# A two-layer graph and attention block on one core: picked queries in four strips, context rows as whole products, and moved work in opening, loop and drain

## The chip, the cores and the metric

The kernel runs on one core of one Trainium2 chip. The metric is the device time of one execution in microseconds (us). Three executions of the kernel before gave 1781.16, 1780.7 and 1781.44 us; their median is 1781.16 us.

## What is computed

The input x holds 128 graphs of 64 nodes with 384 features; `adj` is a 0/1 matrix per graph. Two layers run one after the other, each with a layer norm ahead of it and a residual sum behind it. Cut to what matters:

```python
# layer 1, per graph, on x normalised
att   = (x @ W1.T + b1) @ (x @ W2.T + b2).T / 28
dia   = softmax(where(adj == 0, -1e9, att)); prior = softmax(where(adj == 0, -1e9, 6 * adj))
g1    = softmax(where(adj == 0, -1e9, dia * prior)) @ x @ W3.T + b3
g2    = softmax(where(adj == 1, -1e9, att)) @ g1 @ W4.T + b4
x     = x + g1 + g2
# layer 2, per graph, on x normalised (called hidden)
normed = ln(hidden) * g1 + b1;  scores = sigmoid(normed @ Wr + br)
idx    = the 10 nodes of the 64 with the lowest score
attn   = multi_head_attention(normed, 12 heads of 32; queries only of idx matter) @ Wo + bo
mix    = (normed + scores * pooled) @ Wm + bm
h      = hidden + where(node in idx, attn, mix)
x      = x + h + gelu(ln(h) @ Wf1 + bf1) @ Wf2 + bf2
```

## The kernel before

**Tiling.** The 8192 node rows are cut into 16 groups of 512 rows: 8 graphs, held as 4 tiles t of 128 rows, each with two graphs. Features are 3 chunks c of 128. All eight PSUM banks are given out by hand, and the order on each engine is written out by hand: every engine has its own function with the same skeleton (`opening`, `both`, `drain`, then the MLP), and semaphores link them.

**Stages.** `opening` folds the weights (W2 W1, W4 W3, biases) and runs the graph layer of groups 0 and 1. Then `both(a, b, nxt, far)` stands once, runs 12 times in a hardware loop, and stands once more: in it group b is in the attention layer, group a = b+1 ends its graph layer, group nxt = b+2 begins it, and x of group far is loaded. `drain(a, b)` takes the last two groups (a = 15, b = 14) to their end, with a second set of PSUM banks called `final` for a; there the MLP's weights are split and the first MLP group is begun. The MLP is a second pass over the 16 groups: 12 slices m of the hidden width each, with `up` (9 products into bank 4 or 5), a gelu on ScalarE, `split_hidden` on VectorE and `down` (12 products). In the first MLP group `UP_AHEAD` says how many `up` stand in the drain already.

**Precision.** Most big products are made as three products of high and low parts (`split`, L1420): a high part by ScalarE's copy, a low part by VectorE's subtraction. The others are plain fp32; one of those is two instructions in the trace.

**Names that the change touches.**
- `xt(g)`: TensorE transposes the normalised rows `xn` of a group into banks 3, 1, 0; `xt_take` on ScalarE copies them twice (`XT`, `xt_f`); `xt_lo` on VectorE makes the low part. `queries_t` (L1420, `xt,wa`) needs all three.
- `twice_mapped(g, ts)` is x by W4 W3 for tile t (`w43t`), taken by `v43_take`; `once_mapped` is x by W3 (`w3t`), taken by `v3_take`.
- `fn_t` transposes the attention blocks `FN`, `fn_take` copies them; `nf` multiplies them, `nf_take` copies the result; `x1_rows` (L1515) is the graph layer's last product, `x1_take` its copy on VectorE.
- `keys` is K for the whole group; `gather` picks the 10 nodes of each graph as rows, `gather_t` transposes them to `selT`: per tile 32 columns, of which 20 (`PICKS`, two graphs of 10) are used.
- `picked_queries` (L1577): for each of 3 output chunks m and 3 input chunks c one product with 128 columns of WQ, 80 moving columns. `queries` on VectorE (L1168) writes them into `q_blk` for `attn_logits` (L1588).
- `probable_rows(g, c)` (L1611): probabilities by rows of `nh`, into two banks per c; `u_rows_take` copies each of them to U. Banks repeat, so c = 1 waits for one copy of c = 0, and c = 2 for one copy of c = 1.
- `contexts` (L1622): U by WV in strips of 32 columns, one head each, four side by side in the array; `ctx_take` copies the result to `ctxT`.
- `context_rows` (L1640): `ctxT` by WO, for each c and t one product with 20 columns, landing 32 partitions apart. `scatter` (L1648) puts the rows back, `merge` on VectorE (L1199) sums them into h.
- `by_feature` (L1772) in the opening: a weight by a bias column, 9 products with one moving column.
- In the drain `turned_high` and `turned_low` split the normalised h of the first MLP group, `up` needs the low parts, and `down` of the first group waits for the last `merge`.

The waits that matter here, in `probable_rows` and in `down`:

```python
if c == 1:
    pe.wait_ge(q["u_rows_taken"], g * 6 + 1)
if c == 2:
    pe.wait_ge(q["u_rows_taken"], g * 6 + 3)
...
if first and k == 0:
    pe.wait_ge(h_ready, G * T)
```

Of the kernel before, what the change touches and what calls it, by code (L numbers as in the profile page):

```python
# [26 lines left out]
P = 128  # L27
B, L, D = 128, 64, 384
C = D // P
# [3 lines left out]
T = 4  # L33
# [41 lines left out]
def program(nc, x, adj, gW1, gb1, gW2, gb2, gW3, gb3, gW4, gb4, g1, b1, g2, b2, Wr, br, Wq, bq, Wk, bk,  # L75
# [12 lines left out]
    with ExitStack() as ctx:  # L88
# [44 lines left out]
        ctxT = sb("ctxT", [P, C, GB * K])  # L133
# [147 lines left out]
        W2_AHEAD, UP_AHEAD = 6, 3  # L281
# [107 lines left out]

        def mlp_scalar(act):  # L390
            def group(g, odd, first, last, second=False):
                for m in range(FC):
                    act.wait_ge(mlp["h_mm"], g * FC + m + 1)

                    if not first or m >= R3:
                        act.wait_ge(mlp["h_lo"], g * FC + m - R3 + 1)
                    nc.scalar.activation(hid_f[:, m % R3, :], bank[4 + m % 2][:, :], ACT.Gelu,  # L397
                                         bias=hb[:, m:m + 1]).then_inc(mlp["gelu_done"], 1)
                    if not last and TURN_AT <= m < TURN_AT + C:
                        turned_high(act, g + 1, 1 - odd, m - TURN_AT)  # L400
# [80 lines left out]
        with ExitStack() as c1:  # L481
# [55 lines left out]
            with nc.Block() as block:  # L537
# [113 lines left out]
                def _(act):  # L651

                    def xt_take(g):

                        for c in range(C):
                            act.wait_ge(q["xt_mm"], g * 3 + c + 1)
                            nc.scalar.copy(XT[0][:, c, 0:GT], bank[XT_BANK[c]][:, :]).then_inc(q["xt_hi"], 1)  # L657
                            nc.scalar.copy(xt_f[:, c, :], bank[XT_BANK[c]][:, :]).then_inc(q["xt_taken"], 1)  # L658
                        act.wait_ge(q["xt_hi"], g * 3 + C)
# [103 lines left out]
                    def ctx_take(g, w=usual):  # L763
                        act.wait_ge(q["ctx_mm"], g + 1)
                        nc.scalar.copy(ctxT[:, :, :], w.bank[CTX_BANK][:, 0:C * GB * K].rearrange("p (c n) -> p c n", c=C))\
                            .then_inc(q["ctx_taken"], 1)

                    def both(a, b, nxt, far):
# [18 lines left out]
                        if a is not None:  # L787
                            nf_take(a)
                        if nxt is not None:
                            xt_take(nxt)  # L790
                        if b is not None:
                            k_take(b, (2,))
                            sel_rows_take(b)
# [29 lines left out]
                    def drain(a, b):  # L823
# [6 lines left out]
                        z_exp(b)  # L830
                        fn_take(a)
                        k_take(b, (0,))
# [55 lines left out]
                    def opening():  # L888
# [9 lines left out]
                        high(W43T, "w43_mm", "w43_hi", 4)  # L898
                        act.wait_ge(q["small_loaded"], SMALL)
# [994 lines left out]
```

## Time and profile before

| | us |
|---|---|
| median of three runs | 1781.16 |
| the profiled execution | 1778.11 |
| its span, first to last instruction | 1776.3 |
| TensorE busy in the span | 1753.3 |
| VectorE busy | 1133.7 |
| ScalarE busy | 653.8 |

The rows further down come from two views. The view of stretches gives for each stretch, in this order: its length, then for TensorE (PE), its weight loads (PEld), VectorE (DVE), ScalarE (ACT) and GpSimd (POOL) the busy time with the number of instructions in brackets, then the granted TensorE clock (1.00 is full speed), the share of time in which the DMA engines were busy, and GB/s. The timeline gives for each piece of work its start in the span, its length in us, engine, line, operation, the tiles (written<-read), the shapes and the number of instructions; in square brackets stands the idle time of that engine just before, and who ended it. Matmuls overlap, and their ends are modelled: the distance from one start to the next is what a piece costs TensorE. Instructions of one kind that follow each other are one row.

### The profile page before, as it was taken

The page shows a single profiled execution, that of the slowest core. Times are in us where ns is not written, and L with a number is a line of the kernel's source. Part 1 is how long each engine was busy: PE and PEld are TensorE (multiplying, and loading weights), DVE is VectorE, ACT ScalarE, POOL GpSimd, SP SyncE. Part 2 cuts the span into 40 slices and gives each one's busy share as a digit, 9 for nine tenths or more (in the row PEclk, how much of TensorE's full clock was granted, in tenths as well). Part 3 has the DMA queues.
Part 4 walks back from the last instruction along what each step waited for, and adds up shares of the span by engine and source line. Part 5 has one row for each costly group of instructions (what it writes and reads, how often), then busy time and mean ns, then how long its engine had stood idle before and what let it go on. Part 6 is the DMA issues. An engine that isn't in the chain of part 4 may idle for free.

```text
span 1776.3 us, 34355 instructions
## 1 busy us (share of the span) xinstructions
PE 1753.3 (99%) x13401; PEld 1496.4 (84%) x13401; DVE 1133.7 (64%) x2742; ACT 653.8 (37%) x1271; POOL 70.3 (4%) x68
## 2 busy tenths in 40 slices
PE   8999999999999999999998999999999999999999
PEld 7787887878878788787767999899999999899998
DVE  5788878778777787777786454445445445444443
ACT  3554544445444454444453222222222222122221
POOL 2000000000000000000000000000000000000000
PEclk9999999999999999999999999999999999999999
DMA  6111111101111011111321101111110111111100
GB/s 173 40 40 37 39 56 38 56 35 38 56 38 56 35 38 56 38 56 36 125 73 54 54 19 47 42 53 53 53 53 23 47 35 53 53 53 53 39 33 18
DMA packets 66839, 88.84 MB, mean 50 GB/s; under 512 B 12066, under 2 KB 66340, under 8 KB 66788
## 3 DMA queue, kind: packets, MB, share of 16 engines
q1 hardware_dynamic: 64880, 87.63, 14.7%
q8 instruction: 36, 0.59, 0.1%
q0 software_dynamic: 560, 0.29, 0.1%
q10 hardware_dynamic: 1348, 0.21, 0.1%
q14 instruction: 15, 0.12, 0.0%
HBM read 50.37 MB, written 37.75 MB: 50 GB/s over the span
## 4 chain that ended last, share of the span: by engine, by line
PE 93%; ACT 4%; DVE 2%; issue 1%; POOL 0%; DVEq 0%; ACTq 0%; POOLq 0%
PE bank L1420 28%; PE bank L461 23%; PE bank L319 23%; PE bank L1611 3%; PE bank L1515 2%; PE bank L1640 2%; PE bank L1588 2%; PE bank L1577 2%; PE bank L1472 1%; PE bank L1622 1%; ACT xt_f L658 1%; PE bank L307 1%; PE bank L1528 1%; ACT xt L657 1%; ACT kT L730 1%; PE bank L1648 1%
## 5 line engine op out<-in xcount | busy, mean ns | idle before, releaser
L461 PE MATMUL bank<-w2s,hid 128*128 128x384 f32 x2304 | 436.9, 337 | 0.0
L461 PEld LDWEIGHTS bank<-w2s,hid 128*128 128x128 f32 x2304 | 404.5, 188 | 13.4 <-issue 0.2
L397 ACT ACTIVATE kT<-bank,hb 128x512 f32<-128x512 f32 x192 | 132.1, 689 | 627.1 <-PE bank L319 627.1
L332 DVE CAST hid<-kT 128x512 fp32r<-128x512 f32 x192 | 82.0, 427 | 414.1 <-ACT kT L397 414.1
L319 PE MATMUL bank<-nht,w1s 128*128 128x512 f32 x864 | 216.4, 395 | 2.1 <-DVE nht L298 2.1
L319 PEld LDWEIGHTS bank<-nht,w1s 128*128 128x128 f32 x864 | 160.6, 188 | 32.6 <-DVE nht L298 2.3
L319 PE MATMUL bank<-wk,w1s 128*128 128x512 f32 x576 | 149.5, 394 | 0.0
L334 DVE TENSOR_TENSOR hid<-kT,hid 128x512 fp32r<-128x512 f32 x192 | 133.0, 693 | 6.6
L319 PEld LDWEIGHTS bank<-wk,w1s 128*128 128x128 f32 x576 | 106.6, 187 | 17.5
L1420 PE MATMUL bank<-w3t,xt 128*128 128x384 f32 x576 | 116.6, 347 | 0.0
L1420 PEld LDWEIGHTS bank<-w3t,xt 128*128 128x128 f32 x576 | 98.1, 188 | 18.3 <-issue 16.5
L1420 PE MATMUL bank<-w43t,xt 128*128 128x386 f32 x576 | 112.8, 345 | 0.0
L1420 PE MATMUL bank<-nht,wk 128*128 128x512 f32 x432 | 111.2, 401 | 0.0
L1420 PE MATMUL bank<-xt,wa 128*128 128x512 f32 x432 | 107.3, 399 | 0.0
L1420 PE MATMUL bank<-wmr,nht 128*128 128x386 f32 x576 | 104.9, 339 | 0.0
L1420 PEld LDWEIGHTS bank<-wmr,nht 128*128 128x128 f32 x576 | 101.8, 188 | 0.4
L1420 PEld LDWEIGHTS bank<-w43t,xt 128*128 128x128 f32 x576 | 99.3, 188 | 3.4
L1420 PEld LDWEIGHTS bank<-xt,wa 128*128 128x128 f32 x432 | 78.9, 188 | 17.8 <-issue 0.5
L1420 PEld LDWEIGHTS bank<-nht,wk 128*128 128x128 f32 x432 | 78.5, 188 | 16.3 <-issue 0.6
L319 PE MATMUL bank<-wmr,w1s 128*128 128x512 f32 x288 | 82.8, 396 | 0.0
L665 ACT ACTIVATE v_sb<-bank,cols 128x512 f32<-128x512 f32 x48 | 33.1, 689 | 128.4 <-PE bank L1420 128.4
L319 PEld LDWEIGHTS bank<-wmr,w1s 128*128 128x128 f32 x288 | 54.0, 187 | 13.1
(288 smaller groups left out, 2355.0 us busy)
## 6 DMA issues: line engine op xcount, KB each, us to landing
x_in<-in_x SPq DMA_DIRECT2D x16, 768.0 KB, 4.7
x_scratch<-x SPq DMA_DIRECT2D x16, 768.0 KB, 3.5
x<-x_scratch SPq DMA_DIRECT2D x16, 768.0 KB, 6.1
h_scratch<-y_sb SPq DMA_DIRECT2D x15, 768.0 KB, 3.5
hid<-h_scratch SPq DMA_DIRECT2D x15, 768.0 KB, 4.5
out<-y_sb SPq DMA_DIRECT2D x15, 768.0 KB, 3.6
w_raw<-in_L_ffn_W SPq DMA_DIRECT2D x3, 768.0 KB, 9.0
w_raw<-in_L_ffn_W SPq DMA_DIRECT2D x4, 576.0 KB, 12.3
```

Of the source, the lines that this page charges most:

```text
L319: mm = nc.tensor.matmul(bank[4 + m % 2][:, :], W1S[a][:, c, m * P:(m + 1) * P], NT2B[odd][b][c], start=(c == 0 and i == 0), stop=(c == C - ...
L332: nc.vector.tensor_copy(HID[0][:, m % R3, :], hid_f[:, m % R3, :]).then_inc(mlp["h_hi"], 1)
L334: nc.vector.tensor_tensor(HID[1][:, m % R3, :], hid_f[:, m % R3, :], HID[0][:, m % R3, :], ALU.subtract)\
L397: nc.scalar.activation(hid_f[:, m % R3, :], bank[4 + m % 2][:, :], ACT.Gelu, bias=hb[:, m:m + 1]).then_inc(mlp["gelu_done"], 1)
L461: mm = nc.tensor.matmul(bank[t][:, 0:D], HID[a][:, k % R3, ts], W2S[b][:, k, :], start=(k == 0 and i == 0), stop=(k == FC - 1 and i == 2))
L665: nc.scalar.activation(t_f[:, m, :], bank[T_BANK[m]][:, :], ACT.Identity, bias=cT[:, m:m + 1]).then_inc(q["t_taken"], 1)
L1420: mm = nc.tensor.matmul(out, lhs[a][c], rhs[b][c], start=(c == 0 and i == 0), stop=(c == C - 1 and i == 2))
L1515: mm = nc.tensor.matmul(bank[X1_BANK[t]][parts(i), 0:D], TNF[:, t, i * L:(i + 1) * L], SV[:, t, i, :], start=True, stop=True)
L1577: mm = nc.tensor.matmul(w.bank[Q_BANK][:, m * GB * K:(m + 1) * GB * K], WQ[:, c, tile(m)], selT[:, c, :, 0:PICKS], start=(c == 0), stop=(c ...
L1588: mm = nc.tensor.matmul(w.bank[LG_BANK][f * S:f * S + HQ * K, b * L:(b + 1) * L], q_blk[:, b, of:of + HQ * K], w.kT[:, at:at + L], start=( ...
L1611: mm = nc.tensor.matmul(w.bank[U_BANK[2 * c + i]][:, t * H * K:(t + 1) * H * K], w.nh[r, t, tile(c)], pT[r, t, :, 0:HQ * K], start=True, s ...
L1640: mm = nc.tensor.matmul(w.bank[POOL_BANK][t * S:t * S + PICKS, 0:D], ctxT[:, c, t * PICKS:(t + 1) * PICKS], WO[:, c, :], start=False, stop ...
```

## The change

- `picked_queries` and `by_feature`: instead of 9 products with 128 weight columns, 36 with 32 columns, four side by side, as `contexts` has them.
- `ctxT` holds 32 columns per tile instead of 20, the 12 between cleared once at the start; so `context_rows` is 3 products with 128 columns instead of 12 with 20.
- Opening: W4 W3 before the transposes of group 0's x; two of group 1's three x transposes before `fn_t(0)`; ScalarE's `v_weights` later, with a wait for it on VectorE before `nh_rows(0)`; the key weights' waits behind `t_take`.
- Loop (`both`): `xt(nxt)` before the third keys, `nf` after them; the second `probable_rows` directly behind the first, then three `twice_mapped` in a row. ScalarE follows.
- Drain: the first keys before `spread` and `fn_t`; four `up` instead of three, each one place earlier, none behind `scatter`; the first two gelus among ScalarE's copies; on VectorE two of the three low parts before the logits and the first `split_hidden` before `row_take`.

TensorE in the opening, from the last small bias products (L1803, L1817) to the first queries (`xt,wa`); `cst,xn` are the transposes of x, `w4t,raw_w` is W4 W3. First before, then after:

```order
L1772 MATMUL bank<-cols,raw_w 128x1 x9
L1803 MATMUL bank<-cols,b_bc 128x1 x3
L1447 MATMUL bank<-cst,xn 128x128 x12
L1812 MATMUL bank<-w4t,raw_w 128x384 x9
L1817 MATMUL bank<-w4t,b_bc 128x384 x3
L1818 MATMUL bank<-gnn_rows,kT 128x384
L1420 MATMUL bank<-xt,wa 128x512 x27
```

```order
L1786 MATMUL bank<-cols,raw_w 32x1 x36
L1817 MATMUL bank<-cols,b_bc 128x1 x3
L1825 MATMUL bank<-w4t,raw_w 128x384 x9
L1458 MATMUL bank<-cst,xn 128x128 x12
L1831 MATMUL bank<-w4t,b_bc 128x384 x3
L1832 MATMUL bank<-gnn_rows,kT 128x384
L1431 MATMUL bank<-xt,wa 128x512 x27
```

The transposes of x moved behind W4 W3; the bias products now stand between them and the first queries, and the 9 one-column products are 36.

TensorE in the loop body, from the picked queries (`selT,wq`) to the third set of probable rows; `pT,nh` are the probable rows, `w43t,xt` the twice mapped tiles. First before, then after:

```order
L1577 MATMUL bank<-selT,wq 128x80 x9
L1420 MATMUL bank<-xt,wa 128x512 x9
L1588 MATMUL bank<-kT,q_blk 30x64 x48
L1420 MATMUL bank<-xt,wa 128x512 x18
L1595 MATMUL bank<-cst,kT 128x128 x4
L1420 MATMUL bank<-w43t,xt 128x386 x9
L1611 MATMUL bank<-pT,nh 128x120 x8
L1420 MATMUL bank<-w43t,xt 128x386 x9
L1611 MATMUL bank<-pT,nh 128x120 x8
L1420 MATMUL bank<-w43t,xt 128x386 x18
L1611 MATMUL bank<-pT,nh 128x120 x8
```

```order
L1590 MATMUL bank<-selT,wq 32x80 x36
L1431 MATMUL bank<-xt,wa 128x512 x9
L1602 MATMUL bank<-kT,q_blk 30x64 x48
L1431 MATMUL bank<-xt,wa 128x512 x18
L1609 MATMUL bank<-cst,kT 128x128 x4
L1431 MATMUL bank<-w43t,xt 128x386 x9
L1625 MATMUL bank<-pT,nh 128x120 x16
L1431 MATMUL bank<-w43t,xt 128x386 x27
L1625 MATMUL bank<-pT,nh 128x120 x8
```

Two sets of probable rows now stand together (x16), and three mapped tiles (x27).

TensorE at the end of the drain, from the first up-projection (`nht,w1s`) to the first down-projections (`w2s,hid`); `wo,ctxT` are the context rows, `SV,scatT` the scatter. First before, then after:

```order
L319 MATMUL bank<-nht,w1s 128x512 x9
L1595 MATMUL bank<-cst,SV 128x128 x4
L1611 MATMUL bank<-pT,SV 128x120 x24
L319 MATMUL bank<-nht,w1s 128x512 x9
L1622 MATMUL bank<-U,wv 32x80 x36
L1640 MATMUL bank<-wo,ctxT 20x384 x12
L1648 MATMUL bank<-SV,scatT 128x384 x4
L319 MATMUL bank<-nht,w1s 128x512 x9
L461 MATMUL bank<-w2s,hid 128x384 x24
L319 MATMUL bank<-nht,w1s 128x512 x9
```

```order
L319 MATMUL bank<-nht,w1s 128x512 x9
L1609 MATMUL bank<-cst,SV 128x128 x4
L319 MATMUL bank<-nht,w1s 128x512 x9
L1625 MATMUL bank<-pT,SV 128x120 x24
L319 MATMUL bank<-nht,w1s 128x512 x9
L1636 MATMUL bank<-U,wv 32x80 x36
L319 MATMUL bank<-nht,w1s 128x512 x9
L1653 MATMUL bank<-wo,ctxT 128x384 x3
L1661 MATMUL bank<-SV,scatT 128x384 x4
L465 MATMUL bank<-w2s,hid 128x384 x36
```

Each up-projection moved one place ahead, and the scatter is followed at once by the down-projections.

The diff, cut to its core:

```diff
-        ctxT = sb("ctxT", [P, C, GB * K])
+        ctxT = sb("ctxT", [P, C, T, S])
...
-        W2_AHEAD, UP_AHEAD = 6, 3
+        W2_AHEAD, UP_AHEAD, GELU_AHEAD = 6, 4, 2
...
                     def both(a, b, nxt, far):
...
+                        if nxt is not None:
+                            xt_take(nxt)
+                        if b is not None:
+                            k_take(b, (2,))
                         if a is not None:
                             nf_take(a)
...
                             u_rows_take(b, 0)
-                        if nxt is not None:
-                            v43_take(nxt, (1,))
-                        if b is not None:
                             u_rows_take(b, 1)
                         if nxt is not None:
-                            v43_take(nxt, (2, 3))
+                            v43_take(nxt, (1, 2, 3))
...
                         pt_take(a, final)
+                        gelu(act, 0, 0, True)
                         for c in range(C):
                             u_rows_take(a, c, final)
+                        gelu(act, 0, 1, True)
                         ctx_take(a, final)
...
                         exp_product(0)
-                        v_weights()
+                        xt_take(1, (0,))
                         fn_take(0)
                         nf_take(0)
-                        xt_take(1)
+                        xt_take(1, (1, 2))
+                        v_weights()
...
                         unrouted(a, final)
+                        for c in range(2):
+                            turned_low(dve, 0, 0, c)
                         logits(a, final)
-                        for c in range(C):
-                            turned_low(dve, 0, 0, c)
+                        turned_low(dve, 0, 0, 2)
                         probabilities(a, final)
                         for m in range(W2_AHEAD):
                             w2_low(dve, m)
+                        dve.wait_ge(q["u_rows_mm"], G * 3)
+                        split_hidden(dve, 0, 0, True)
                         row_take(a, final)
-                        split_hidden(dve, 0, 0, True)
                         merge(a, final)
...
                         both_scales(0)
+                        dve.wait_ge(q["wv_ready"], C)
                         nh_rows(0)
...
                         for m in range(C):
                             for c in range(C):
-                                mm = nc.tensor.matmul(w.bank[Q_BANK][:, m * GB * K:(m + 1) * GB * K], WQ[:, c, tile(m)],
-                                                      selT[:, c, :, 0:PICKS], start=(c == 0), stop=(c == C - 1))
+                                for j in range(HC):
+                                    h = m * HC + j
+                                    mm = nc.tensor.matmul(w.bank[Q_BANK][j * DH:(j + 1) * DH, m * GB * K:(m + 1) * GB * K],
+                                                          WQ[:, c, h * DH:(h + 1) * DH], selT[:, c, :, 0:PICKS],
+                                                          start=(c == 0), stop=(c == C - 1))
...
                         for c in range(C):
-                            for t in range(T):
-                                mm = nc.tensor.matmul(w.bank[POOL_BANK][t * S:t * S + PICKS, 0:D], ctxT[:, c, t * PICKS:(t + 1) * PICKS], WO[:, c, :],
-                                                      start=False, stop=(c == C - 1), skip_group_check=True)
+                            mm = nc.tensor.matmul(w.bank[POOL_BANK][:, 0:D], ctxT[:, c, :, :], WO[:, c, :],
+                                                  start=False, stop=(c == C - 1), skip_group_check=True)
...
                         mixed(b, range(T))
+                        keys(b, (0,))
+                        spread(b)
                         fn_t(a)
-                        spread(b)
-                        keys(b, (0,))
                         keys(b, (1,), late=lambda: nf_inputs(a))
...
                         fn_t(0)
                         nf_inputs(0)
                         nf(0)
-                        xt(1)
+                        xt(1, cs=(2,))
```

## Rows read from the trace of the kernel before

**Rows 1.** View of stretches: opening, loop, drain, MLP

```profile
0.00:91.00 91.00, 84.85 (x530) 69.16 (x531) 59.48 (x171) 39.58 (x87) 16.11 (x24) 0.94 0.36 104
91.00:869.00 778.00, 776.39 (x7867) 631.50 (x7865) 619.24 (x1669) 383.19 (x827) 36.16 (x27) 1.00 0.13 43
869.00:956.00 87.00, 74.85 (x828) 57.52 (x827) 64.58 (x168) 42.48 (x79) 2.65 (x2) 1.00 0.29 101
956.00:1776.30 820.30, 817.26 (x4182) 738.27 (x4180) 390.44 (x737) 188.54 (x280) 15.36 (x15) 1.00 0.13 45
```

**Rows 2.** Timeline of TensorE, one loop group

```profile
358.00 1.62 PE L1472 MATMUL bank<-xt_f,v_sb 128*64 128x64 f32 x48
359.55 1.45 PE L1622 MATMUL bank<-U,wv 128*32 128x80 f32 x72
360.93 1.84 PE L1420 MATMUL bank<-w3t,xt 128*128 128x384 f32 x9
...
362.81 2.13 PE L1640 MATMUL bank<-wo,ctxT 128*20 128x384 f32 x24
...
392.61 2.23 PE L1577 MATMUL bank<-selT,wq 128*128 128x80 f32 x18
394.64 2.33 PE L1420 MATMUL bank<-xt,wa 128*128 128x512 f32 x9
```

**Rows 3.** Timeline of TensorE, the same group, twice mapped tiles

```profile
350.66 1.86 PE L1420 MATMUL bank<-w43t,xt 128*128 128x386 f32 x9
...
353.54 3.45 PE L1420 MATMUL bank<-w43t,xt 128*128 128x386 f32 x18
```

**Rows 4.** Timeline of TensorE, drain, first two sets of probable rows

```profile
940.38 1.16 PE L1611 MATMUL bank<-pT,SV 64*128 64x120 f32 x16 [0.77 <-ACT pT L748]
942.18 1.16 PE L1611 MATMUL bank<-pT,SV 64*128 64x120 f32 x16 [0.65 <-ACT U L761]
```

**Rows 5.** Timeline of VectorE, the same loop group, query block

```profile
394.88 1.66 DVE L1168 TENSOR_TENSOR q_blk<-bank,cols 32x240 f32<-32x240 f32 x4 [0.67 <-PE bank L1577]
```

**Rows 6.** Timeline of ScalarE, the same loop group, copies of nf

```profile
384.35 0.74 ACT L706 COPY TNF<-bank 64x256 f32<-64x256 f32 x2
```

**Rows 7.** Timeline of TensorE, opening, up to the first queries

```profile
17.88 2.07 PE L1772 MATMUL bank<-cols,raw_w 128*128 128x1 f32 x18
...
23.95 2.79 PE L1447 MATMUL bank<-cst,xn 128*128 128x128 f32 x12 [2.90 <-DVE xn L974]
26.54 6.12 PE L1812 MATMUL bank<-w4t,raw_w 128*128 128x384 f32 x18
...
35.36 6.46 PE L1420 MATMUL bank<-xt,wa 128*128 128x512 f32 x27
```

**Rows 8.** Timeline of VectorE, opening, first step of the attention logits

```profile
49.76 0.42 DVE L1018 TENSOR_TENSOR att_sb<-bank,small 128x256 f32<-128x256 f32 x1 [2.89 <-PE bank L1472]
```

**Rows 9.** View of stretches, opening

```profile
20.00:26.00 6.00, 3.10 (x16) 3.04 (x16) 2.64 (x13) 0.92 (x2) 1.04 (x1) 0.50 0.81 295
26.00:28.00 2.00, 2.00 (x9) 1.47 (x8) 1.39 (x2) 2.00 (x6) 0.00 (x0) 0.79 0.00 0
```

**Rows 10.** Timeline of TensorE, opening, blocks and graph products of group 0

```profile
62.23 0.66 PE L1490 MATMUL bank<-cst,FN 128*128 128x128 f32 x4 [0.95 <-DVE FN L1061]
63.56 0.68 PE L1503 MATMUL bank<-TNF,FN 64*64 64x64 f32 x16 [0.68 <-ACT TNF L699]
...
66.78 3.28 PE L1515 MATMUL bank<-SV,TNF 128*64 128x384 f32 x16
```

**Rows 11.** Timeline of VectorE, drain, graph rows and last merge

```profile
888.30 2.42 DVE L1070 TENSOR_TENSOR x<-bank,y_last 128x384 f32<-128x384 f32 x4 [1.03 <-PE bank L1515]
...
953.13 1.95 DVE L1199 TENSOR_TENSOR y_last<-bank,y_last 128x384 f32<-128x384 f32 x4
```

**Rows 12.** Timeline of TensorE, drain, first up-projection and context rows

```profile
936.19 2.37 PE L319 MATMUL bank<-nht,w1s 128*128 128x512 f32 x9 [2.12 <-DVE nht L298]
...
949.30 2.13 PE L1640 MATMUL bank<-wo,ctxT 128*20 128x384 f32 x24 [0.48 <-ACT ctxT L765]
```

More of the change, by code:

```diff
@@ L388, in mlp_gpsimd, with gelu @@
             mlp_groups(pool, group)
+        def gelu(act, g, m, first):
+            act.wait_ge(mlp["h_mm"], g * FC + m + 1)
+            if not first or m >= R3:
+                act.wait_ge(mlp["h_lo"], g * FC + m - R3 + 1)
+            nc.scalar.activation(hid_f[:, m % R3, :], bank[4 + m % 2][:, :], ACT.Gelu,
+                                 bias=hb[:, m:m + 1]).then_inc(mlp["gelu_done"], 1)
         def mlp_scalar(act):
@@ L392, in group @@
                 for m in range(FC):
[L393 to L398, printed above, removed]
+                    if not first or m >= GELU_AHEAD:
+                        gelu(act, g, m, first)
                     if not last and TURN_AT <= m < TURN_AT + C:
@@ L658, in xt_take @@
                             nc.scalar.copy(xt_f[:, c, :], bank[XT_BANK[c]][:, :]).then_inc(q["xt_taken"], 1)
+                        if C - 1 not in cs:
+                            return
                         act.wait_ge(q["xt_hi"], g * 3 + C)
@@ L934, in _ @@
                     nc.vector.memset(pool_w[:, :, :], 0.0)
+                    nc.vector.memset(ctxT[:, :, :, PICKS:S], 0.0)
                     nc.vector.memset(q_blk[:, :, :], 0.0).then_inc(q["ones_set"], 1)
@@ L1435, in strip, with xt @@
                         return slice(t * S, (t + 1) * S)
-                    def xt(g, first=False):
+                    def xt(g, first=False, cs=range(C)):
                         pe.wait_ge(q["xn_ready"], g * T + T)
-                        for c in range(C):
+                        for c in cs:
                             if not first and c < 2:
@@ L1665, in both @@
                         if b is not None:
-                            keys(b, (1,), late=lambda: nf_inputs(a))
+                            keys(b, (1,))
+                        if nxt is not None:
+                            xt(nxt)
+                        if b is not None:
+                            keys(b, (2,), late=lambda: nf_inputs(a))
                         elif a is not None:
@@ L1771, in by_feature @@
                             for c in range(C):
-                                mm = nc.tensor.matmul(into[:, at + m:at + m + 1], lhsT[:, c, tile(m)], rhs[:, c:c + 1],
-                                                      start=(c == 0), stop=(c == C - 1))
+                                for j in range(HC):
+                                    h = m * HC + j
+                                    mm = nc.tensor.matmul(into[j * DH:(j + 1) * DH, at + m:at + m + 1], lhsT[:, c, h * DH:(h + 1) * DH],
+                                                          rhs[:, c:c + 1], start=(c == 0), stop=(c == C - 1))
                         return mm
```

30 lines of the change are left out of this document (13 added, 17 removed).

## The prediction

> **What bounds the kernel now.** I began with the busy times by stage [rows 1]. TensorE is busy 776.4 of 778.0 us in the loop over groups (91 to 869 us) and 817.3 of 820.3 in the MLP (956 us on). The reader is to see two kinds of place. In loop and MLP an edit is worth just what it takes from TensorE's own queue, or adds to it as a wait. Only in the opening (0 to 91 us, 6.2 us idle) and the drain (869 to 956 us, 12.2 us idle) can an edit of the order win idle time. Next I read TensorE's timeline for one loop group [rows 2, 3], and asked of each moved product who releases it and what that engine does just then. The loop body for a group stands 14 times (12 turns and two copies written out), so 0.1 us per group is 1.4 us. All sums are made against the profiled execution (1778.11 us, of which 1776.3 is span); the median of the three runs is 3.05 us above it, and I take the same difference off the median.
>
> **The loop, per group.**
> Picked queries: 9 full products (18 instructions) start at 392.61 and the next work at 394.64, so they cost 2.03 us [rows 2]. The changed form, 36 products of 32 columns of weights by 80 columns, four strips side by side, is already in the kernel: the contexts, 72 instructions from 359.55 to 360.93, 1.38 us, also between a 64-column product and a full one. Gain 0.65. That four strips may read the same moving columns is shown by the old context rows: 24 instructions of 384 columns in four strips take 2.13 us [rows 2], no longer than about six would alone.
> By the Trainium skill ("TensorE: Matmul & The Clock Gate", section "Wait — 56ns, not 53.3ns?") the starts of small matmuls never come closer than about 25 ns, by which 72 would take 1.80 us (an estimate) and the gain be 0.23. The trace disagrees: 1.38 us for 72 is 19 ns, and the measurement decides.
> Is the gain passed on? The next consumer is VectorE's query block (1.66 us), which stood 0.67 us waiting for the picked queries [rows 5]. That is just the 0.65 by which they come sooner, so VectorE keeps up with nothing to spare. All 0.65 is taken.
> Context rows: 12 strip products are 2.13 us [rows 2]. Six instructions of the new form are a third of the opening's 18 for W4 W3, 6.12 us [rows 7], so 2.04. Gain 0.09. Copying with gaps is the same number of elements.
> Probable rows: the second set now stands directly behind the first, where nine mapping products stood between. It waits until ScalarE has copied the first half of the first set (`u_rows_taken` in `probable_rows`). The drain already has this pattern: one set starts at 940.38, the next at 942.18; of these 1.80 us 0.65 is a wait for ScalarE's U [rows 4], a little more from start to start. In the loop ScalarE first copies a mapped tile, which ends about when the products end; I take 0.73. Cost 0.73.
> In return three mapping tiles run in a row: 9 instructions alone are 1.86, 18 in a row 3.45 [rows 3], so each further nine is 1.59 and one break less is worth between 0 and 0.27; I take 0.18.
> Transposing x for the next group moves ahead of the third keys, and `nf` behind them. TensorE's total is the same, but ScalarE's two `nf` copies (0.74) [rows 6] now end just before its copy of the gathered rows, which the next transposes wait for. Between 0 and 0.74; since ScalarE starts on x some 0.7 sooner, I take 0.10.
> Sum: -0.65 - 0.09 + 0.73 - 0.18 + 0.10 = -0.09, so -1.3 us for 14 groups. The edit that costs and the edit that gains nearly cancel. The bounds of the small terms give about -6 to +6 us.
>
> **The opening.** TensorE waited 2.90 us for the normalised rows before transposing x (23.95) [rows 7]. W4 W3 does not need them and now goes first, so the wait goes. `by_feature` in strips: 2.07 us [rows 7] becomes at most 1.45, the contexts' busy time [rows 2]; twice, but the first time TensorE then waits for the low part of W2 W1 anyway. Gain 0.6. What is late next: the first queries need ScalarE's copies of x, which now start after W4 W3; the bias products lie between as cover, by my count just enough. VectorE must start the attention logits 3.5 sooner, behind the second group's x load; it stood idle 2.89 us before them [rows 8] and the load moves about 1 us, so about 0.4 is spare. The granted clock was 0.50 from 20 to 26 us and 0.79 in the two after [rows 9], thus 1.2 GHz for some 2.9 us after work had resumed at 23.95, 1.45 lost. The one-column products that come before the drop remain, so I let the same loss remain, now on W4 W3. Gain 3.5, between 2.0 (more time at 1.2 GHz) and 5.0 (none).
> Later TensorE waits 0.95 for the attention blocks and 0.68 for their transposed copy [rows 10]. Two of the three x transposes now fill the first wait; the second remains. `v_weights` goes off ScalarE's way; VectorE's new wait for it (ahead of `nh_rows(0)`, with the second group's logits and x rows queued behind it) stands some 14 us after ScalarE has done it. Gain 0.95, between 0.3 and 2.2 (if the x copies come so early that the graph products follow at once).
> Opening: -4.4 us. The cleared gap of `ctxT` is one small VectorE memset while TensorE warms up: nothing.
>
> **The drain.** `keys(0)` now fills TensorE's wait for the blocks, and the graph products come sooner; but VectorE had waited only 1.03 for them [rows 11] and is then held by its picks, so all behind it (normalised rows, query blocks, logits) moves by 1.03. The picked queries' gain vanishes there into the wait for these rows. With the context rows -1.1.
> In the last group two of three low parts go ahead of the logits, and the first up-projection's wait of 2.12 [rows 12] becomes two shorter ones (third low part, probabilities); from VectorE's order I get 0.3 sooner. The second up-projection covers the wait for pT (0.77) [rows 4], the fourth the wait for ctxT (0.48) [rows 12]. But the scatter is then last, with no up-projection (2.37 us) [rows 12] behind it, and the first down-projection waits for the merge of 1.95 us [rows 11], which was covered. -0.3 - 0.77 - 0.48 + 1.95 = +0.4. The fourth up-projection was only moved here, it is no cost. The gelus stand between ScalarE's copies, where it was free.
> Drain: -0.7, between -2.5 and +1.7 (third low part and merge both in full, or 1.2 GHz for a while after the merge).
>
> **Sum.** -1.3 - 4.4 - 0.7 = -6.4 us: span 1769.9, its execution 1771.7, and off the median 1774.8.
>
> **Rivals.**
> *The wait eats more.* If the copy of the first probable rows slips a further 0.25 us because ScalarE is still at the mapped tile, the loop is +0.16 per group and the total -2.9: 1778.3, no change. For it: ScalarE has three copies there; against: they are short, and end as the products do.
> *The loop gains.* If the break saved (0.27) and an earlier x hide a further 0.4 per group, -5.6 more: 1769.2. For it: the transposes behind the gathered rows have some wait to lose; against: the order does not move those rows forward.
> *Strips do not run at the contexts' pace* (slower). Place: the picked queries, 14 times. The attention's 64-column products take 1.55 us for 48 instructions (358.00 to 359.55) [rows 2], 32 ns each; at that 72 cost 2.33, a loss of 0.30 instead of a gain of 0.65. Then 14 x 0.95 = 13.3 more, total +6.9: 1788.1. It turns the sign from 0.46 us per group on, 72 in 1.84 us or 26 ns each. Against it: the contexts have the very shape.
> By the skill's 25 ns the time would be 14 x 0.42 = 5.9 us above my sum, about no change (an estimate); the trace contradicts it.
> *The clock falls in the loop* (slower). If the new wait lets the granted clock drop once per group, 1.45 each [rows 9] makes +20 less 6.4: 1795. It decides from five groups on. Against it: in the drain two such waits in a row (0.77 and 0.65) [rows 4] left that stage's clock at 1.00 [rows 1].
>
> **How the numbers follow.** Forecast (1771 to 1777.5) 0.57, the loop gains 0.13, the wait eats more or the opening gives back (within 0.2%) 0.20, strips slow 0.06, clock 0.04. 0.2% is 3.6 us, about what a measurement here can tell from no change. Faster 0.57 + 0.13 = 0.70, same 0.20, slower 0.10. The range must reach into the better case and over the unchanged one: 1767.5 to 1781.5, leaving out the two slower cases and a little of the best.
>
> **What would show it.** Picked queries: 72 instructions in 1.4 us, the query block's wait near 0. The second probable rows: a wait of about 0.7 on ScalarE's U, once per group; the loop's total within 3 us of before. Opening: no wait of 2.9 us before x, first queries near 32 us instead of 35.36 [rows 7], graph products of group 0 done near 65.6 instead of 70.1 [rows 10]. Drain: an idle of about 2 us before the first down-projection. I am wrong if the loop moved by more than 5 us either way, or if the attention logits in the opening did not come sooner.

## The result and the profile after

The changed kernel took 1772.76 us (median of 5 runs, 1771.65 to 1773.95) against 1781.44 (5 runs, 1780.7 to 1782.9): ratio 0.9951, 95% interval 0.9941 to 0.9962, 8.7 us or 0.5% faster. The forecast was 1774.8. The profiled execution after took 1772.76 us, its span is 1771.0; the one before had 1776.3, so only 5.3 us of the 8.7 can be found between the two traces: the profiled execution before (1778.11 us) was quicker than the median of its kernel.

Stages after, from the view of stretches (columns as in [rows 1]). The stages are cut where they now end, at the first and the last mixing product of the loop and near the fifth up-projection:

```profile
0.00:91.00 91.00, 84.86 (x659) 67.38 (x659) 61.67 (x178) 42.20 (x92) 16.11 (x24) 0.96 0.35 104
91.00:863.00 772.00, 759.87 (x8373) 630.93 (x8373) 616.34 (x1667) 381.15 (x827) 36.01 (x27) 1.00 0.13 44
863.00:956.00 93.00, 81.02 (x916) 63.19 (x915) 69.30 (x172) 40.73 (x76) 2.65 (x2) 0.96 0.28 98
956.00:1771.00 815.00, 811.91 (x4143) 733.65 (x4141) 383.68 (x729) 187.80 (x278) 15.38 (x15) 1.00 0.13 45
```

TensorE is now idle for 12.1 us of the loop, where it was 1.6 [rows 1], and yet the loop is shorter. Between the starts of fixed products the four stages moved so:

| stage | before, us | after, us | difference | forecast |
|---|---|---|---|---|
| opening, to the first mixing product | 93.92 | 91.16 | -2.76 | -4.4 |
| loop, to the last whole set of them | 778.62 | 772.12 | -6.50 | -1.3 |
| drain, to the fifth up-projection | 91.06 | 93.03 | +1.97 | -0.7 |
| from there to the end | 812.70 | 814.69 | +1.99 | 0 |

The total came near the forecast because errors of both signs cancelled, which is luck; no stage came out as written. The timeline of TensorE after, one loop group (start, us, then as in [rows 2]):

```profile
332.31 1.45 PE L1590 MATMUL bank<-selT,wq 128*32 128x80 f32 x72
333.69 2.35 PE L1431 MATMUL bank<-xt,wa 128*128 128x512 f32 x9
...
344.25 1.16 PE L1625 MATMUL bank<-pT,nh 64*128 64x120 f32 x16
346.10 1.16 PE L1625 MATMUL bank<-pT,nh 64*128 64x120 f32 x16 [0.69 <-ACT U L767]
347.18 5.03 PE L1431 MATMUL bank<-w43t,xt 128*128 128x386 f32 x27
352.15 1.16 PE L1625 MATMUL bank<-pT,nh 64*128 64x120 f32 x16
...
357.86 0.27 PE L1646 MATMUL bank<-cst,scat 128*128 128x128 f32 x1
357.97 2.10 PE L1653 MATMUL bank<-wo,ctxT 128*128 128x384 f32 x6
359.61 2.02 PE L1431 MATMUL bank<-w3t,xt 128*128 128x384 f32 x9
361.56 0.93 PE L1661 MATMUL bank<-kT,scatT 32*128 32x384 f32 x8
```

The picked queries take 1.38 us from start to start (2.03 before [rows 2]). The second probable rows wait 0.69 us for ScalarE, as forecast. The context rows take 1.64 to the start of the next product, which used to start 2.06 after them, and yet their busy time of 2.10 is nearly that of [rows 2], 2.13. Here lies a trap: the six new instructions start 0.32 us apart, the six rounds of four strips 0.30 to 0.32, so the products themselves became no quicker. What changed lies at their two ends: the row ahead of them takes 0.11 instead of 0.20, and the mapping row behind them is marked only 0.03 us after the sixth instruction but then lasts 1.95 to the scatter, where it took 1.77.

The opening, same view:

```profile
14.93 0.78 PE L1786 MATMUL bank<-cols,raw_w 128*32 128x1 f32 x72
16.96 1.18 PE L1793 MATMUL bank<-cst,raw_w 128*128 128x128 f32 x9 [1.25 <-DVE wa L1317]
18.07 0.78 PE L1786 MATMUL bank<-cols,raw_w 128*32 128x1 f32 x72
18.77 0.83 PE L1817 MATMUL bank<-cols,b_bc 128*128 128x1 f32 x6
21.98 8.54 PE L1825 MATMUL bank<-w4t,raw_w 128*128 128x384 f32 x18 [2.38 <-issue]
30.36 1.47 PE L1458 MATMUL bank<-cst,xn 128*128 128x128 f32 x12
...
34.54 1.66 PE L1431 MATMUL bank<-xt,wa 128*128 128x512 f32 x6
...
60.40 1.09 PE L1458 MATMUL bank<-cst,xn 128*128 128x128 f32 x8
61.42 0.66 PE L1501 MATMUL bank<-cst,FN 128*128 128x128 f32 x4
62.76 0.68 PE L1514 MATMUL bank<-TNF,FN 64*64 64x64 f32 x16 [0.68 <-ACT TNF L705]
```

The wait of 2.90 us for x [rows 7] is gone, but W4 W3 now stands behind 2.38 us that no other engine ends ("issue"), and takes 8.54 us where it took 6.12. The attention logits on VectorE start at 48.95 instead of 49.76 [rows 8], so they came 0.81 us sooner, not 3.5. The stretches with the clock:

```profile
20.00:22.00 2.00, 0.02 (x1) 0.05 (x1) 1.21 (x8) 0.00 (x0) 0.57 (x1) 0.55 1.05 379
22.00:24.00 2.00, 2.00 (x3) 1.13 (x4) 1.50 (x4) 0.00 (x0) 0.47 (x1) 0.50 0.99 369
24.00:26.00 2.00, 2.00 (x5) 1.05 (x4) 0.29 (x3) 0.00 (x0) 0.00 (x0) 0.50 0.32 118
26.00:28.00 2.00, 2.00 (x6) 1.20 (x5) 0.00 (x0) 0.00 (x0) 0.00 (x0) 0.75 0.04 16
```

The granted clock stays near 0.5, thus 1.2 GHz, while W4 W3 runs; before, much of that time was idle anyway. Further on in the opening, two stretches of the kernel before and the same two after:

```profile
64.00:66.00 2.00, 2.00 (x20) 1.93 (x14) 1.93 (x12) 1.56 (x4) 0.00 (x0) 0.59 0.00 0
66.00:68.00 2.00, 2.00 (x10) 1.02 (x11) 1.64 (x4) 2.00 (x5) 0.00 (x0) 0.55 0.00 0
```

```profile
64.00:66.00 2.00, 1.74 (x13) 0.77 (x12) 2.00 (x9) 1.98 (x5) 0.00 (x0) 1.00 0.04 8
66.00:68.00 2.00, 2.00 (x11) 0.78 (x8) 2.00 (x5) 2.00 (x5) 0.00 (x0) 1.00 0.00 0
```

The drain, timeline of TensorE, then VectorE's last merge and the stretch behind it:

```profile
923.35 1.67 PE L319 MATMUL bank<-nht,w1s 128*128 128x512 f32 x6 [0.19 <-DVE nht L298]
926.00 0.96 PE L319 MATMUL bank<-nht,w1s 128*128 128x512 f32 x3 [0.99 <-DVE nht L298]
...
928.18 3.88 PE L319 MATMUL bank<-nht,w1s 128*128 128x512 f32 x9
...
945.34 0.93 PE L1661 MATMUL bank<-SV,scatT 32*128 32x384 f32 x8 [0.65 <-DVE SV L1201]
948.41 8.06 PE L465 MATMUL bank<-w2s,hid 128*128 128x384 f32 x36 [2.14 <-issue]
956.31 2.26 PE L319 MATMUL bank<-nht,w1s 128*128 128x512 f32 x9
```

```profile
946.36 1.95 DVE L1207 TENSOR_TENSOR y_last<-bank,y_last 128x384 f32<-128x384 f32 x4 [1.07 <-PE bank L1661]
```

```profile
948.40:952.00 3.60, 3.59 (x12) 3.60 (x13) 3.57 (x6) 0.00 (x0) 0.00 (x0) 0.53 0.60 218
```

Two things were not in the forecast: an up-projection of 3.88 us instead of 2.37 [rows 12], and a first run of down-projections that takes 7.90 us for 36 (before, 24 and 12 took 4.25 and 2.08 from start to start). Behind the merge the clock stood at 0.53 for 3.6 us. The 2.14 us are marked "issue", but VectorE's merge ends just there (946.36 + 1.95).

### The profile page after: what moved, and what is told of

Its sections match the earlier page's. It is cut to its first block, busy times and chain, and to the rows that moved or that the text cites. A ratio compares the mean times of both kernels' runs of the same rounds, so it can differ in the third digit from the quotient of the medians.

```text
span 1771.0 us, 35724 instructions
## 1 busy us (share of the span) xinstructions
PE 1737.7 (98%) x14085; PEld 1495.2 (84%) x14085; DVE 1131.0 (64%) x2743; ACT 651.9 (37%) x1271; POOL 70.2 (4%) x68
## 4 chain that ended last, share of the span: by engine, by line
PE 91%; ACT 6%; DVE 2%; issue 1%; POOL 0%; ACTq 0%; DVEq 0%
PE bank L1431 28%; PE bank L465 23%; PE bank L319 23%; PE bank L1526 2%; PE bank L1625 2%; PE bank L1653 2%; PE bank L1602 2%; PE bank L1483 1%; ACT xt_f L662 1%; PE bank L1636 1%; PE bank L307 1%; PE bank L1539 1%; PE bank L1590 1%; ACT xt L661 1%; PE bank L1661 1%
## 5 line engine op out<-in xcount | busy, mean ns | idle before, releaser
L1431 PE MATMUL bank<-w43t,xt 128*128 128x386 f32 x576 | 109.2, 343 | 0.0
```

The costliest lines, as they stand in the source:

```text
L1431: mm = nc.tensor.matmul(out, lhs[a][c], rhs[b][c], start=(c == 0 and i == 0), stop=(c == C - 1 and i == 2))
```

## Experiments

All times are medians; each ratio is to the kernel before on the same chip. "Group" is one fourteenth of the loop.

**1. Probable rows apart again** (the changed kernel, else as it is):

```diff
                             probable_rows(b, 0)
+                        if nxt is not None:
+                            twice_mapped(nxt, (1,))
+                        if b is not None:
                             probable_rows(b, 1)
                         if nxt is not None:
-                            twice_mapped(nxt, (1, 2, 3))
+                            twice_mapped(nxt, (2, 3))
```

(ScalarE's copies likewise.)

> The changed kernel, with the loop's second probable rows again behind a mapped tile (TensorE and ScalarE). Theory: the second set waits 0.69 to 0.76 us for ScalarE's copy in each of 14 groups, and three mapped tiles in a row give back 0.2; without it the loop is 14 x 0.5 to 0.55 = 7 to 7.7 us shorter: about 1765.5 us, 0.9% under the kernel before. Rival: the wait covers a lateness that then shows at the next place (the query block on VectorE or the probabilities), the time stays at 1771 to 1774.

1763.92 us, ratio 0.9899 (0.9884 to 0.9914). TensorE's timeline:

```profile
342.42 1.16 PE L1628 MATMUL bank<-pT,nh 64*128 64x120 f32 x16
343.51 1.84 PE L1434 MATMUL bank<-w43t,xt 128*128 128x386 f32 x9
345.28 1.16 PE L1628 MATMUL bank<-pT,nh 64*128 64x120 f32 x16
346.37 3.44 PE L1434 MATMUL bank<-w43t,xt 128*128 128x386 f32 x18
```

No wait, and a group is 0.60 us shorter than after the change. This one edit of the change costs 8.4 us of the loop.

**2. Fourth up-projection last:**

```diff
                         contexts(a, final)
-                        up(pe, 0, 0, 3, True)
                         context_rows(a, final)
                         scatter(a, final)
+                        up(pe, 0, 0, 3, True)
```

> The changed kernel, with the drain's fourth up-projection again behind the scatter. Theory: it covers the wait of 2.1 us ahead of the first down-projection, and TensorE's clock does not fall to 1.2 GHz there (1.5 us lost in the changed kernel); 0.5 us come back as a wait for the context rows' copy: 3 us less, about 1769.7 us. Rival: the wait only moves to VectorE's third split of the hidden rows, and the clock falls all the same: less than 1 us.

1769.48 us, ratio 0.9933 (0.9919 to 0.9947); the drain is 2.59 us shorter than after the change (90.44), and the clock stays at 1.00 behind the merge. The up-projection covers the merge; the slow up-projection earlier in the drain remains (3.89 us).

**3. Picked queries alone**, in the kernel before:

```diff
-    mm = nc.tensor.matmul(w.bank[Q_BANK][:, m * GB * K:(m + 1) * GB * K], WQ[:, c, tile(m)],
-                          selT[:, c, :, 0:PICKS], start=(c == 0), stop=(c == C - 1))
+    for j in range(HC):
+        h = m * HC + j
+        mm = nc.tensor.matmul(w.bank[Q_BANK][j * DH:(j + 1) * DH, m * GB * K:(m + 1) * GB * K],
+                              WQ[:, c, h * DH:(h + 1) * DH], selT[:, c, :, 0:PICKS],
+                              start=(c == 0), stop=(c == C - 1))
```

> The kernel before with the picked queries alone in four strips. Theory: 0.65 us in each of 14 loop groups, nothing in the drain, where the rows of the next group are waited for: 9.1 us less than before, about 1772.3 us; loop group 54.97 instead of 55.62 us. Rival: the query block on VectorE, which had 0.67 us of waiting, holds the logits up: 0 to 3 us.

1771.48 us, ratio 0.9948 (0.9935 to 0.9962). A group is 0.60 us shorter than before, the whole loop 8.5: as much as the whole change gave (8.7 in the total).

**4. Whole context rows alone**, in the kernel before:

```diff
-        ctxT = sb("ctxT", [P, C, GB * K])
+        ctxT = sb("ctxT", [P, C, T, S])
...
-    for t in range(T):
-        mm = nc.tensor.matmul(w.bank[POOL_BANK][t * S:t * S + PICKS, 0:D], ctxT[:, c, t * PICKS:(t + 1) * PICKS], WO[:, c, :],
-                              start=False, stop=(c == C - 1), skip_group_check=True)
+    mm = nc.tensor.matmul(w.bank[POOL_BANK][:, 0:D], ctxT[:, c, :, :], WO[:, c, :],
+                          start=False, stop=(c == C - 1), skip_group_check=True)
```

(The copy into `ctxT` and the clearing of its gaps likewise.)

> The kernel before with the context rows alone as whole products. Theory from the trace of the changed kernel: the stretch from the scatter's transpose to the scatter fell from 4.03 to 3.70 us, so 0.33 in each of 14 loop groups and 0.1 to 0.3 in the drain's two: 4.6 to 5.2 us less, about 1776.5 us. Rival (the prediction's term): 0.09 per group, 1.4 us less, about 1780 us; the rest of the 0.33 then comes from the other edits.

1778.52 us, ratio 0.9984 (0.9975 to 0.9993). The loop is 4.2 us shorter (0.30 per group), near the theory and not the prediction's term; the total is only 2.9 shorter. What ate most of the rest is the subject of the last pair of runs.

**5. Products by feature as nine full ones again**, in the changed kernel:

```diff
-    for j in range(HC):
-        h = m * HC + j
-        mm = nc.tensor.matmul(into[j * DH:(j + 1) * DH, at + m:at + m + 1], lhsT[:, c, h * DH:(h + 1) * DH],
-                              rhs[:, c:c + 1], start=(c == 0), stop=(c == C - 1))
+    mm = nc.tensor.matmul(into[:, at + m:at + m + 1], lhsT[:, c, tile(m)], rhs[:, c:c + 1],
+                          start=(c == 0), stop=(c == C - 1))
```

> The changed kernel, with the opening's one-column products again as 9 full ones each. In the changed kernel TensorE stood 2.38 us before W4 W3 though no engine it waits for was late, and a 16 KB packet of the instruction queue landed during that time. Theory: TensorE ran through the 144 strip instructions in 0.7 us each and was then out of instructions; with the old form it is busy until about 21 us, so the wait ahead of W4 W3 shrinks below 1 us, the first queries start at about 34.5 us as before, and the whole is unchanged within 1 us (1772). Rival: the wait is a late release by ScalarE or VectorE; then it moves by what they move, not below 2 us, and the opening is 1 us longer.

1771.6 us, ratio 0.9944 (0.993 to 0.9958). TensorE's timeline:

```profile
20.92 8.68 PE L1823 MATMUL bank<-w4t,raw_w 128*128 128x384 f32 x18
```

The wait before W4 W3 is gone, and the first queries start at 33.62 instead of 34.54. So the 2.38 us come with the strips: in all six traces with strips and W4 W3 first (after, 1, 2, 7, 9, 12) the wait is 2.18 to 2.61, and in both without strips (5, 10) it is absent. That it is the supply of instructions is an inference: all that the product waits for was over at 19.4 us, and a packet of the instruction queue of 16 KB ran from 19.4 to 20.5. In those six traces W4 W3 starts 1.5 to 1.6 us behind the end of this packet; in 5 and 10 it starts before the packet ends. The time does not tell the two forms apart.

**6. x transposes ahead of the third keys alone**, in the kernel before:

```diff
-                            keys(b, (1,), late=lambda: nf_inputs(a))
+                            keys(b, (1,))
+                        if nxt is not None:
+                            xt(nxt)
+                        if b is not None:
+                            keys(b, (2,), late=lambda: nf_inputs(a))
...
                             nf(a)
-                        if nxt is not None:
-                            xt(nxt)
                         if b is not None:
-                            keys(b, (2,))
                             gather(b)
```

> The kernel before with x for the next group transposed ahead of the third keys in the loop, and nf behind them (TensorE and ScalarE), nothing else. Theory from the trace of the changed kernel: two changes of array shape become cheaper, 0.15 us per group, less 0.05 by a later copy of the gathered rows: loop group 55.5 instead of 55.62 us, 1.5 us less in all, about 1780 us. Rival (the prediction's term): 0.10 us per group more, 1.4 us longer, about 1782.8.

1781.06 us, ratio 0.9999 (0.9989 to 1.0008): too small for the timing. In the trace the group is 0.08 us shorter, not 0.10 longer.

**7. Edits 1 and 2 together:**

> The changed kernel with both, the loop's probable rows apart and the drain's fourth up-projection behind the scatter. Theory: the two places do not touch, so their gains add (8.8 and 3.3 us measured one at a time): about 1760.6 us, 1.17% under the kernel before. Rival: the profile's idle time is counted twice, 1763.

1761.3 us, ratio 0.9889 (0.9873 to 0.9904): the two gains add. The drain is 88.90 us, 2.58 less than in run 1, and its whole up-projections take 2.34 to 2.38 us, so the slow one is absent here.

**8. x ahead of W4 W3 again**, in the changed kernel:

```diff
+                        xt(0, first=True)
                         pe.wait_ge(q["u_step"], 2)
...
-                        xt(0, first=True)
```

> The changed kernel with the transposes of group 0's x again ahead of W4 W3. Theory: W4 W3 first gains little, because TensorE stands still until about 22 us either way and its clock then is 1.2 GHz either way; x first waits until about 24 us, the first queries start at 35 to 35.5 instead of 34.54 us: 0.5 to 1 us longer, about 1773.5. Rival (the prediction's term): the wait of 2.9 us comes back in full, 2.9 us longer, about 1775.7.

1775.18 us, ratio 0.9965 (0.9952 to 0.9977), 2.4 us above the changed kernel's median. The wait for x is 4.45 us and W4 W3 is back at 6.38, first queries at 36.10. The move of W4 W3 is worth some 1.6 us there, between what the theory gave it and the forecast's 2.9.

**9 and 10. All low parts behind the logits again**, in the kernel of 7, and with that the full products by feature:

```diff
-                        for c in range(2):
-                            turned_low(dve, 0, 0, c)
                         logits(a, final)
-                        turned_low(dve, 0, 0, 2)
+                        for c in range(C):
+                            turned_low(dve, 0, 0, c)
```

> The changed kernel with the loop's probable rows apart again and the fourth up-projection last (the kernel of the seventh run, 1761.3 us), and with all three low parts in the drain behind the last logits again, as in the kernel before. Theory (the low parts between the logits split TensorE's one wait of 2.12 us into three pieces with few products between, and the granted clock falls there to about 0.8 for 10 us; one wait in one piece leaves it at 1.00, as in the kernel before): granted clock 1.00 in the two slices behind the first up-projection, that wait back at about 2.1 us, the drain 0.5 to 1.5 us shorter, total about 1760.3. Rival (the clock falls there for another reason, such as the wait for the normalised rows ahead of it or the up-projections spread between the probable rows): clock again about 0.8 to 0.86, the drain 0.3 us longer, total about 1761.6.

> The same kernel, and the opening's products by feature as 9 full ones again instead of 36 strip products. Theory (many short instructions, each with its weights, ahead of W4 W3 let TensorE run out of supplied instructions; the strips there cost more than they save): no wait of about 2.4 us ahead of W4 W3, first queries 0.5 to 1 us sooner than in the other run of this pair, total 0.5 to 1 us lower, about 1759.5. Rival (the wait before W4 W3 only hides another one): first queries at the same time within 0.2 us, total the same.

1761.8 us (ratio 0.9893, 0.9876 to 0.9909) and 1761.78 (0.9894, 0.9878 to 0.9911): no different from 7. Here the theory of the split wait fell. TensorE's timeline of 9:

```profile
916.29 3.59 PE L319 MATMUL bank<-nht,w1s 128*128 128x512 f32 x9 [2.12 <-DVE nht L298]
...
920.39 2.39 PE L319 MATMUL bank<-nht,w1s 128*128 128x512 f32 x9
```

With one wait, as before, the up-projection is slow all the same (clock 0.71 from 915 to 920), where 7, with the split waits, kept 1.00. Of the traces whose low parts are split, up to here, an up-projection took about 3.9 us in three (the changed kernel, 2, 5) and none over 2.4 in three (1, 7, 8). With one wait it was slow, 3.0 to 3.6, in three (6, 9, 10) and not in three (before, 3, 4). In 8 the clock fell too, but just ahead of the up-projections (0.71 from 920 to 925 us); runs 11 and 12 below add one slow trace with one wait (3.34) and one quick trace with split waits. So the order does not decide it; what does stays open. It weighs on every comparison of drains: run 6, whose drain has the instructions of the kernel before, took 94.30 us for it instead of 91.06. In 10 the wait before W4 W3 is gone again, but the queries start only 0.23 us sooner than in 9, and the total is the same, so neither form of the products by feature shows a gain.

**11 and 12. Where the tensors stand.** In all traces with the wider `ctxT` the stretch from the fifth up-projection to the end was 814.6 to 814.7 us, in those without it 812.7, though not one instruction there differs. Run 11 is the kernel before with an unused tensor, run 12 the kernel of 7 with the wide one out of the way:

```diff
         ctxT = sb("ctxT", [P, C, GB * K])
+        sb("gap", [P, C * (T * S - GB * K)])
```

```diff
-        ctxT = sb("ctxT", [P, C, T, S])
+        sb("old_ctxT", [P, C * GB * K])
...
         g2c, b2c = (sb(n, [P, C]) for n in ("g2c", "b2c"))
+        ctxT = sb("ctxT", [P, C, T, S])
```

> The kernel before with one unused tensor of 576 bytes per partition behind ctxT, the size by which ctxT grew for the gaps; nothing else is changed, no instruction added. In all runs so far with the wider ctxT the stretch from the fifth up-projection of the MLP to the end is 814.6 to 814.7 us, in the three without it (the kernel before, picked queries only, x transposes only) 812.7. Theory (the wider tensor moves every later tensor by 576 bytes, and the MLP's products are a little slower at the new addresses): that stretch 814.6 here too, total 1 to 2 us over the kernel before. Rival (the difference is of single executions, or comes with the gapped copy and the whole products): 812.7, total as before.

> The kernel of the seventh run (1761.3 us: the changed kernel, the loop's probable rows apart, the fourth up-projection last) with ctxT put behind all other tensors and an unused one of its old size in its old place, so that all others stand where they stood in the kernel before. Theory of the addresses: from the fifth up-projection to the end 812.7 instead of 814.7 us, total about 1759.3. Rival (the difference comes from something else in the change): 814.7, total about 1761.3.

Run 11: 1783.87 us, ratio 1.0013 (1.0004 to 1.0022), that stretch 814.62. Run 12: 1758.92 us, ratio 0.9877 (0.9861 to 0.9893), the stretch 812.69. Groups by line, TensorE, 990 to 1750 us (count, busy us, mean ns of one), of run 11 and of run 12:

```profile
L462 PE MATMUL bank<-w2s,hid 128*128 128x384 f32 x2115 | 403.7, 339 | 0.0
```

```profile
L466 PE MATMUL bank<-w2s,hid 128*128 128x384 f32 x2126 | 403.5, 337 | 0.0
```

The down-projections and, by less, the up-projections take longer per product when their operands stand 576 bytes further on. It is shown both ways, with no instruction added or taken; which operand's place matters was not tried. It is not even: behind up-projections that read `nht`, twelve down-projections take 2.11 us from start to start instead of 2.08 (68 such runs, some 1.8 us), while behind those that read the other buffer (`wmr`) they take 2.11 at either place, to within 0.01. In the loop the moved tensors gain a little: 0.54 us in run 11, 0.72 between runs 12 and 7. Run 12 is the best kernel: 21.5 us under the kernel before.

## Why the prediction was right or wrong

The sign and the range held, the point is 2.0 us off. But the account behind it failed by its own sign: it was to be wrong if the loop moved by more than 5 us, and the loop moved by 6.50, just outside the bounds of -6 to +6. What lies near the point is the sum of a loop that gained 5.2 us more than forecast and an opening, a drain and an MLP that together came out 6.3 us above theirs. Step by step:

- **Picked queries** (-0.65 per group): -0.60 in run 3. Right, and VectorE passed it on.
- **Second probable rows** (+0.73 - 0.18 = +0.55): the wait is 0.69, three tiles in a row take 4.97 us where two runs took 5.17, and run 1 gives +0.60. Right.
- **Context rows** (-0.09): -0.30 in run 4, wrong. The step "six instructions of the new form are a third of 6.12" has the product right (0.32 us an instruction in either place); what failed is that two busy times were compared and the change from strips to whole products and back was put at nothing. From the scatter's transpose to the scatter, run 4 has 3.70 us where the kernel before has 4.03: some 0.09 less ahead of the context rows and 0.22 behind their last start, and nearly nothing within them.
- **x before the third keys** (+0.10): -0.08 in run 6. The sign is wrong: I charged ScalarE's later `nf` copies, but TensorE waits only 0.18 us for the gathered rows in run 6 (0.07 more than before), while x and the keys around it gain 0.16.
- **Loop in sum**: the runs' -0.60, -0.30, -0.08 and +0.60 make -0.38 per group of the -0.46 measured; the remaining -0.08 has no run of its own.
- **Opening, first part** (-3.5): -0.82 between the two traces. W4 W3 started 1.97 us sooner than the first work of this stretch before (21.98 against 23.95), not 3.5: the products by feature were quick (0.70 us from start to start), but the wait of 2.38 took that back. From there to the queries it took 12.56 us instead of 11.41, because it runs at 1.2 GHz where TensorE used to wait. The step that failed is "I let the same loss remain": the low clock lasts to about 27 us, as before, and idle time had hidden part of it. The five traces with the old opening (before, 3, 4, 6, 11) have the first queries at 35.36 to 36.62, mean 36.07; the six with the new one (after, 1, 2, 7, 9, 12) at 33.98 to 35.14, mean 34.38: typically -1.7.
- **Opening, second part** (-0.95): -1.72. The graph products come at 64.28 with the clock at 1.00; in the old opening it was at 0.59 and 0.55 between 64 and 68 us, and over these 4 us at 0.50 to 0.73 in runs 3, 4 and 6. The filled wait gained its own length and the clock with it; no run puts this order back alone, so that the one brought the other is argued. Over both parts the first queries of group 1 come 2.5 us sooner here, and 3.8 as a mean over the same traces.
- **Drain** (-0.7): up to the last group -1.48 (forecast -1.1). Then +3.45 instead of +0.4. Some 1.5 of it is the slow up-projection, which comes and goes between traces of either order. Run 1, without it, has 91.48 us, +0.4 on before. What remains is mainly the fourth up-projection's move: forecast -0.48 + 1.95 = +1.47, measured +2.59 by run 2 and +2.58 between runs 1 and 7, as the clock falls behind the wait for the merge and the first down-projections pay for it. The drain's bound for a lower clock covered the term's miss, but the drain as a whole (+1.97) ended above its bound of +1.7. VectorE's new order and the keys ahead of `fn_t` have no run of their own.
- **"The cleared gap of ctxT: nothing"**: it costs 1.9 us in the MLP, which I held to be untouched (the loop gives some 0.5 of it back, run 11). The gap was costed as a copy and a memset, never as 576 bytes.
- **Rivals**: the loop gained, as the better rival said (6.9 us by its sum), though not through the break saved: of the 0.37 us per group by which the loop beat the forecast, the context rows have 0.21 and the earlier x 0.18, and the other terms nearly cancel. The strips ran as the contexts do: 72 in 1.38 us. The Trainium skill ("TensorE: Matmul & The Clock Gate", section "Wait — 56ns, not 53.3ns?") puts about 25 ns between the starts of small products; the trace has 19 ns as a mean at 80 columns and, in the opening, 72 in 0.70 us, 10 ns each, at one column. The trace's single starts show how: the four strips of a round start 6 or 7 ns apart, the rounds about 70 ns apart at 80 columns and from 31 ns at one. The clock did not fall in the loop: 1.00, with a wait of 0.69 in each group.

## What to carry to other kernels

Split a change into its edits before judging it: here one edit gave all of the gain (the picked queries), another took nearly as much away (the probable rows side by side), and the best kernel keeps the first without the second. Price instructions at the clock of the place they will stand in, and over a stretch that takes in their neighbours: a busy time leaves out what the change of shape costs at both ends, and the next single start can mislead. Filling a wait that lay at 1.2 GHz, 2.90 us long before the change, returned some 1.6 us (run 8). When a tensor grows, keep all others at their addresses, and look at a stage that was not touched: its duration is a control for everything else.

## What was not expected of the hardware

- Moving operands by 576 bytes changed the down-projection from 337 to 339 ns and the MLP by 1.9 us of 813, with the same instructions (runs 11 and 12).
- Products of one column and 32 columns of weights start 10 ns apart as a mean (72 in 0.70 us), but two bursts of 72 were followed by 2.38 us in which TensorE ran nothing; with 36 instructions of the full form in place of the 144 there was no such wait (runs 5 and 10).
- Six whole products and six rounds of four strips take the same 1.6 us from first to last start; changing from strips to whole products saved 0.3 us at the two ends (run 4).
- The same instructions at the same place of the drain ran at a granted clock of 1.00 in some traces and, in stretches of 5 us, 0.50 to 0.86 in others, worth 1.0 to 1.5 us on an up-projection and 3.2 us on the whole drain of run 6. One trace of a kernel does not price a stretch behind a thin one.
